# Expert outputs added into the result by accumulating scatters, shared-expert tiles joined and first, the group-pair loop written out, a new order table

## The chip, the cores and the metric

One Trainium2 chip, one of its cores, one launch. The metric is the device time of one execution in microseconds. TensorE (PE), VectorE (DVE), ScalarE (ACT), GpSimd (POOL) and the queue engine SyncE (SP) each run their own program and meet at semaphores.

## What is computed

The reference is a small vision tower over 64 images, each a sequence of 17 tokens (a class token and 16 patches) of width 256, all in float32. Cut to its frame:

```
h = tokens(x) @ W, with a class token in front            # (64, 17, 256)
h = h + attention(layernorm(h))                           # 16 heads
h = h + attention + top-2-of-8 experts (layernorm(h))     # with rotary, layer norms
h = h + gated linear attention with 4 routed memories (layernorm(h))
xt = layernorm(h)                                         # 1088 tokens
scores = softmax(xt @ Wr); topk_w, topk_idx = top_k(scores, 2)
topk_w = topk_w / (topk_w.sum(-1) + 1e-20)
out = sum over the token's 2 experts of topk_w * (silu(xt @ Wg[e]) * (xt @ Wu[e])) @ Wd[e]
shared = (silu(xt @ Sg) * (xt @ Su)) @ Sd
return h + out + shared
```

The change touches the last five lines: the routed experts (8 of them, inner width 512) and the shared one.

## The kernel before

**Tower.** Tokens go through the tower in 10 groups of 7 sequences (119 rows, the last group 17). A group has four parts: `begin`, `front`, `back` and `route`. `all_groups` runs `back` of one group beside `front` of the next; on each engine the steps of the parts are merged by the numbers in the table `PLACES` (a step with the smaller number stands earlier). Groups go in pairs; pairs 0 to 3 are a hardware loop (`Fori`, L250), the last pair is written out. The last pair's `back_last` is merged with four tiles of the shared expert (`shared`, groups 0 to 3).

**Routing rows.** `route` (L1387 on DVE, L1101 on POOL) picks each token's two experts, counts its place in each expert's region with two small matmuls (L771, L772), and POOL scatters the normalized row twice into the DRAM tensor `expert_rows` with indirect DMAs (L1107). Expert number, probability and place stay in the SBUF tile `picked`. The residual stream stays in `h_all`.

**Expert phase.** `expert_phase` starts when all engines have left the tower's block (L1439). Its list `TILE` has 2 shared tiles (groups 4, 5), then 24 routed tiles of 128 rows of one expert each, then 4 shared tiles (groups 6 to 9). For each routed tile SP loads 128 rows of `expert_rows` into one of 4 buffers `xs` (L1507), PE transposes them (L1534, L1535), multiplies by both up weights (L1542, twice 4 records), transposes the inner product (L1559) and multiplies by the down weights (L1569). A shared tile has the up products of L1549 (2 times 16 records) and the down product of L1577. ACT and DVE make the activation between (L1617 to L1629, L1731 to L1739). ACT copies the result to `y` (L1640, two buffers), SP stores it into the DRAM tensor `expert_out` (L1511). A shared tile's result is added to `h_all` by DVE (L1745).

**End.** After the last store of `expert_out`, POOL gathers each token's two rows with 20 indirect DMAs (L1668) at positions that DVE worked out in `weights_and_places` (L1706), DVE weighs and adds them (`weigh`, L1751), and SP stores `h_all` to the result (L1522).

## Time and profile before

| | |
|---|---|
| median of 3 runs | 942.39 us (941.77 to 944.01) |
| profiled execution, its own time | 947.41 us |
| span of its trace | 945.6 us |
| PE busy | 808.0 us (85%) |
| DVE busy | 525.9 us (56%) |
| ACT busy | 361.1 us (38%) |
| POOL busy | 191.0 us (20%) |
| granted TensorE clock, mean | 0.92 of full speed |

The span is the time from the first to the last instruction of the trace; the profiled execution took 1.8 us more than it. Busy shares are means over phases with different limits, so the argument goes by stretch.

### The profile page before, as it was taken

To read this page: it belongs to the slowest core of one execution; us is meant where nothing else is said; L and a number is where in the kernel's file an instruction comes from. 1 tells how busy PE (TensorE), PEld (TensorE's weight loads), DVE (VectorE), ACT (ScalarE), POOL (GpSimd) and SP (SyncE) were. 2 spreads that over 40 slices of the span, in tenths; PEclk is the share of its full clock that TensorE was granted. 3 is DMA by queue.
4 is the path that set the end of the run, shared out by engine and by line. 5 is a ranking of instruction groups with operands and counts; after the bars stand their busy time and mean duration, and the time that the engine had idled before them with its cause. 6 is when DMAs were issued, how large, how long until landed. Compare 5 with 4: busy or idle time off the path is not lost. (4 is left out here: it accounts for less than half of the span.)

```text
span 945.6 us, 17295 instructions
## 1 busy us (share of the span) xinstructions
PE 808.0 (85%) x6378; PEld 583.9 (62%) x6378; DVE 525.9 (56%) x1556; ACT 361.1 (38%) x1000; POOL 191.0 (20%) x238
## 2 busy tenths in 40 slices
PE   5778988978988879889879889879889699999992
PEld 3546757746756747757657667657367565666691
DVE  1346566575576665675665675754645445444434
ACT  1334514514515415425315335234142255555540
POOL 2001312221222222213113114123212100000035
PEclk8798998997999998989979999979799799999995
DMA  9870000001000010000010000020083211111113
GB/s 367 325 235 1 2 1 12 1 12 34 1 11 2 1 44 1 2 11 2 1 44 1 2 11 2 1 78 2 6 338 136 80 35 40 45 49 46 35 49 106
DMA packets 24969, 51.31 MB, mean 54 GB/s; under 512 B 3936, under 2 KB 20896, under 8 KB 23344
## 3 DMA queue, kind: packets, MB, share of 16 engines
q1 hardware_dynamic: 20896, 44.04, 13.0%
q0 software_dynamic: 3840, 4.49, 1.8%
q10 hardware_dynamic: 144, 1.57, 0.5%
q8 instruction: 59, 0.97, 0.4%
q14 instruction: 30, 0.25, 0.1%
HBM read 34.14 MB, written 15.93 MB: 53 GB/s over the span
## 5 line engine op out<-in xcount | busy, mean ns | idle before, releaser
L1542 PE MATMUL ps<-arena,xsT 128*128 x192 | 90.3, 592 | 0.0
L1041 POOL TENSOR_TENSOR rstd<-ve,roots 119x1 f32<-119x1 f32 (+1 forms) x60 | 35.8, 596 | 255.3 <-DVE ve L1126 255.0
L480 PE MATMUL ps<-arena,xT 128*119 128x256 f32 (+1 forms) x240 | 74.2, 437 | 14.3 <-DVE xT L1207 10.6
L597 PE MATMUL ps<-arena,xT 128*119 128x512 f32 (+1 forms) x160 | 83.2, 648 | 0.0
L844 ACT ACTIVATE xT<-ps 128x238 f32<-128x238 f32 x70 | 26.0, 371 | 109.2 <-PE ps L464 108.8
L480 PEld LDWEIGHTS ps<-arena,xT 128*119 128x119 f32 (+1 forms) x240 | 42.6, 199 | 30.0 <-DVE xT L1207 13.4
L1199 DVE TENSOR_REDUCE mxh<-ps 119x4 f32<-119x476 f32 (+1 forms) x80 | 45.5, 604 | 25.9 <-PE ps L551 25.2
L1668 POOL DMA_INDIRECT token_rows<-expert_out,posu x20 | 22.1, 1108 | 170.0 <-DMA expert_out<-y 164.2
L881 ACT ACTIVATE area<-ps,mxh 119x119 f32<-119x119 f32 (+1 forms) x160 | 39.8, 353 | 42.2 <-DVE mxh L1199 42.2
L881 ACT ACTIVATE arena<-ps,mxh 119x119 f32<-119x119 f32 x160 | 42.5, 385 | 27.4 <-DVE mxh L1199 27.4
L1542 PEld LDWEIGHTS ps<-arena,xsT 128*128 128x128 f32 x192 | 34.6, 190 | 24.2 <-issue 23.0
L493 PE MATMUL ps<-xT,arena 128*128 128x119 f32 (+1 forms) x320 | 43.7, 293 | 6.3 <-ACT xT L844 6.3
L493 PEld LDWEIGHTS ps<-xT,arena 128*128 128x128 f32 x320 | 40.4, 204 | 13.4 <-issue 7.7
L1569 PE MATMUL ps<-arena,hmT 128*128 x192 | 45.5, 380 | 1.6 <-DVE xsT L1726 1.6
L1569 PEld LDWEIGHTS ps<-arena,hmT 128*128 128x128 f32 x192 | 36.3, 190 | 16.6 <-issue 12.9
L597 PEld LDWEIGHTS ps<-arena,xT 128*119 128x119 f32 (+1 forms) x160 | 27.5, 188 | 29.6 <-issue 26.3
L1731 DVE SCALAR_TENSOR_TENSOR ex<-ps,ex 128x512 f32<-128x512 f32 (+2 forms) x30 | 20.1, 670 | 41.1 <-ACT ex L1624 41.1
L1617 ACT ACTIVATE ex<-ps 128x512 f32<-128x512 f32 (+2 forms) x30 | 17.4, 580 | 54.4 <-PE ps L1542 34.0
L505 PE MATMUL ps<-arena 128*119 128x256 f32 x120 | 30.4, 407 | 7.1 <-DMA arena<-in_patches 7.1
L1736 DVE TENSOR_TENSOR ex<-ex,ps 128x512 f32<-128x512 f32 (+2 forms) x30 | 20.0, 666 | 20.4 <-ACT ex L1629 20.4
L473 PE MATMUL ps<-arena,xT 128*119 128x96 f32 (+1 forms) x120 | 22.5, 320 | 10.3 <-ACT xT L844 10.3
L473 PEld LDWEIGHTS ps<-arena,xT 128*119 128x119 f32 (+1 forms) x120 | 18.2, 211 | 19.5 <-ACT xT L844 10.1
(323 smaller groups left out, 1783.2 us busy)
## 6 DMA issues: line engine op xcount, KB each, us to landing
arena<-in_experts SPq DMA_DIRECT2D x8, 1536.0 KB, 10.0
expert_rows<-zeros SPq DMA_DIRECT2D x8, 1152.0 KB, 11.7
arena<-in_l SPq DMA_DIRECT2D x1, 3882.0 KB, 27.3
arena<-in_patches SPq DMA_DIRECT2D x10, 357.0 KB, 4.0
xs<-expert_rows SPq DMA_DIRECT2D x24, 128.0 KB, 2.0
expert_out<-y SPq DMA_DIRECT2D x24, 128.0 KB, 1.7
arena<-in_l SPq DMA_DIRECT2D x1, 2789.0 KB, 12.7
arena<-in_l0f SPq DMA_DIRECT2D x1, 2700.0 KB, 18.6
```

The lines of the kernel that those rows point to most:

```text
L473: last = mm(PS[u][:tk, 0, 0:FILL_G], xT[u][:, (at + c) * TOK:(at + c) * TOK + tk], view(C[w], c * n, [1, FILL_G]), start=(c == 0), stop=(c ...
L480: last = mm(PS[u][:tk, bank, 0:n], xT[u][:, (at + c) * TOK:(at + c) * TOK + tk], w[:, c * n:(c + 1) * n], start=(c == 0), stop=(c == KC - 1))
L493: last = mm(PS[u][:, j // 2, (j % 2) * TOK:(j % 2) * TOK + tk], w, xT[u][:, (2 * k + c) * TOK:(2 * k + c) * TOK + tk], start=(c == 0), sto ...
L505: last = mm(PS[u][:TOK, 2, 0:E], xp[u][:, c * TOK:(c + 1) * TOK], C["w_tok"][:, c * E:(c + 1) * E], start=(c == 0), stop=(c == FC - 1))
L597: last = mm(PS[u][:tk, 1 + j % 3, :], xT[u][:, c * TOK:c * TOK + tk], C["w_exp0"][:, c * NE0 * E + j * 512:c * NE0 * E + (j + 1) * 512], s ...
L844: return A(xT[u][:, to * TOK:(to + 2) * TOK], PS[u][:, bank, 0:2 * TOK], ACT.Copy)
L881: last = A(dA[u][:tk, hd * TOK:hd * TOK + tk], PS[u][:tk, hd // 4, (hd % 4) * TOK:(hd % 4) * TOK + tk], ACT.Exp, scale=-1.0, bias=mxh[u][: ...
L1041: G.tensor_tensor(rstd[u][:tk, :], ve[u][:tk, :], roots[:tk, 0:1], ALU.pow).then_inc(rstd_ready[half], 1)
L1199: V.tensor_reduce(mxh[u][:tk, 4 * b:4 * b + 4], view(PS[u][:tk, b, :], 0, [TOK, 4], [1, tk]), AX.X, ALU.min).then_inc(maxed, 1)
L1542: last = mm(PS[u][:, 1 + p, :], xsT[u][:, c * 128:(c + 1) * 128], view(arena[:], e_at + (p * KC + c) * FF, [1, FF]), start=(c == 0), stop= ...
L1569: last = mm(PS[u][:, 0, 256:512], hmT[u][:, c * 128:(c + 1) * 128], view(arena[:], e_at + 2 * KC * FF + c * E, [1, E]), start=(c == 0), st ...
L1668: G.indirect_dma_start(rows[:n, at:at + E], None, y_d, bass.IndirectOffsetOnAxis(posu[:n, k * GROUPS + g:k * GROUPS + g + 1], 0)).then_inc ...
```

## The change

- **Accumulating writes.** `expert_out`, the gathers, `weights_and_places` and `weigh` are gone. SP first stores all of `h_all` to the result. Then, for each tile, POOL adds `y` into the result in DRAM: a direct DMA with an add for a shared tile, an indirect scatter with an add for a routed tile. Before each one POOL waits for the landing of the one before. ACT scales a routed tile's rows by their weights as it copies them to `y`, and before it overwrites a `y` buffer it waits for the landing of the DMA of two tiles before.
- **Marks.** A scattered row is 260 wide instead of 256: behind the 256 values stand two weight marks, the token's row number and its first expert. Rows of a region that no token fills carry a row number past the end of the result, and the scatter skips them. DVE works out a row's weight and number from these marks in `copy_rows`, three small operations for each routed tile. `route` on DVE has four small operations more for each group.
- **Joined shared tiles.** The 612 tokens of groups 4 to 9 are cut into 5 tiles of 122 or 123 rows instead of 6 of 119 (the last of 17). All 5 come first, then the 24 routed tiles.
- **Row buffers outlive the groups.** `xn_row` and `row_u` are kept, so the wait for the last scatters moves from the end of the tower's block (SP) to just ahead of the first `xs` load.
- **Loop written out.** Pairs 0 to 3 are plain code.
- **New numbers in `PLACES`.** Two lines stand here for the table; what they move is shown below.

```diff
@@ PLACES, "pe"
-        "begin_first": (187.2, 519, 573.5, 669.2, 692.6),
+        "begin_first": (165.5, 414, 568.8, 641, 701.5),
...
@@ all_groups
-    with eng.Fori(0, PAIRS - 1) as i:
+    for i in range(PAIRS - 1):
...
@@ tower_kernel, SP
-            sp.wait_ge(pool_ready, 1)
+            sp.wait_ge(pool_ready, 3)
             sp.wait_ge(landed["late"], 32)
             for e in range(NE1):
-                sp.dma_start(xs_d[e * REGION:(e + 1) * REGION, :].rearrange("(p n) e -> p n e", p=128),
-                             view(zeros[:], 0, [0, FULL], [1, E])).then_inc(cleared, 16)
+                sp.dma_start(xs_d[e * REGION:(e + 1) * REGION, :].rearrange("(n p) e -> p n e", p=128),
+                             view(blank[:], 0, [0, FULL], [1, E + MARKS])).then_inc(cleared, 16)
+            sp.dma_start(xs_d[NE1 * REGION:, :], blank[:]).then_inc(cleared, 16)
...
-            for u in UU:
-                sp.wait_ge(scattered[u], PAIRS * 32)
@@ route, DVE
                 dve.wait_ge(counted_rows, nth(i, 0, 1, u))
+                wait()
+                TS(xn_row[u][:, ROW:ROW + 1], xn_row[u][:, ROW:ROW + 1], float(2 * TOK), None, ALU.add)
+                mark(STT(psum[u][:tk, :], pc[u][:tk, 0:1], 1e-20, pc[u][:tk, 1:2], ALU.add, ALU.add))
                 mark(TT(place[u][:tk, :], held[:tk, :], PS[u][:tk, 0, 16:16 + NE1], ALU.add))
                 wait()
-                mark(TT(held[:TOK, :], held[:TOK, :], PS[u][:TOK, 0, 24:24 + NE1], ALU.add))
+                mark(V.reciprocal(rps[u][:tk, :], psum[u][:tk, :]))
+                mark(TT(held[:], held[:], PS[u][:, 0, 24:24 + NE1], ALU.add))
                 mark(TT(chose2, chose2, view(place[u][:tk], 0, [0, 2], by_expert), ALU.mult))
                 wait()
+                TT(xn_row[u][:tk, W1:W1 + 1], pc[u][:tk, 1:2], rps[u][:tk, :], ALU.mult)
+                STT(xn_row[u][:tk, DW:DW + 1], pc[u][:tk, 0:1], pc[u][:tk, 1:2], rps[u][:tk, :], ALU.subtract, ALU.mult)
                 mark(V.tensor_reduce(row_f[u][:tk, :], chose2, AX.X, ALU.add))
                 wait()
-                V.tensor_copy(view(picked[:tk], (2 * i + u) * 6 + 4, [1, 2]), row_f[u][:tk, :])
@@ expert_phase
-    TILE = ([("shared", TAIL_TILES + n) for n in range(LEAD_TILES)] + [("routed", j) for j in range(TILES)]
-            + [("shared", g) for g in range(TAIL_TILES + LEAD_TILES, GROUPS)])
+    FIRST_TOK = TAIL_TILES * TOK
+    SHARED = -(-(B * S - FIRST_TOK) // 128)
+    CUTS = [FIRST_TOK + (B * S - FIRST_TOK) * n // SHARED for n in range(SHARED + 1)]
+    TILE = [("shared", n) for n in range(SHARED)] + [("routed", j) for j in range(TILES)]
@@ expert_phase, SP
             if j >= AHEAD:
-                sp.wait_ge(r_turned, j - AHEAD + 1)
+                sp.wait_ge(row_marked, j - AHEAD + 1)
...
-        def store(j):
-            sp.wait_ge(y_copied, j + 1)
-            sp.dma_start(y_d[j * 128:(j + 1) * 128, :], y[j % 2][:]).then_inc(y_stored[j % 2], 16)
-
+        sp.wait_ge(shared_added, TAIL_TILES)
+        for g in range(GROUPS):
+            sp.dma_start(out_d[g * TOK:g * TOK + rows_of(g), :], h_all[:rows_of(g), g, :]).then_inc(out_stored, 16)
         sp.wait_ge(tables, 1)
+        for u in UU:
+            sp.wait_ge(scattered[u], PAIRS * 32)
         for j in range(AHEAD):
             load(j)
...
@@ expert_phase, ACT, copy_y
             act.wait_ge(downed, t + 1)
-            if j >= 2:
-                act.wait_ge(y_stored[j % 2], j // 2 * 16)
-            A(y[j % 2][:], PS[t % 2][:, 0, 256:512], ACT.Copy).then_inc(y_copied, 1)
+            if t >= 2:
+                act.wait_ge(y_stored[t % 2], t // 2 * 16)
+            if routed(t):
+                act.wait_ge(row_marked, j + 1)
+                A(y[t % 2][:], PS[t % 2][:, 0, 256:512], ACT.Copy, scale=weight[:, j:j + 1]).then_inc(y_copied, 1)
+            else:
+                n = tokens_of(j)[1]
+                A(y[t % 2][:n, :], PS[t % 2][:n, 3, 0:E], ACT.Copy).then_inc(y_copied, 1)
@@ expert_phase, POOL
-        pool.wait_ge(tables, 2)
-        for u in UU:
-            pool.wait_ge(y_stored[u], (TILES - u + 1) // 2 * 16)
-        for g in range(GROUPS):
-            n = rows_of(g)
-            for k in (0, 1):
-                at = (2 * g + k) * E
-                G.indirect_dma_start(rows[:n, at:at + E], None, y_d,
-                                     bass.IndirectOffsetOnAxis(posu[:n, k * GROUPS + g:k * GROUPS + g + 1], 0)).then_inc(fetched[g // 4], 16)
+        pool.wait_ge(out_stored, GROUPS * 16)
+        for t in range(ALL):
+            j = TILE[t][1]
+            pool.wait_ge(y_copied, t + 1)
+            if t:
+                pool.wait_ge(y_stored[(t - 1) % 2], ((t - 1) // 2 + 1) * 16)
+            if is_shared(t):
+                first, n = tokens_of(j)
+                G.dma_start(out_d[first:first + n, :], y[t % 2][:n, :], accum_op=ALU.add).then_inc(y_stored[t % 2], 16)
+            else:
+                G.indirect_dma_start(out_d, bass.IndirectOffsetOnAxis(row_no[:, j:j + 1], 0), y[t % 2][:], None,
+                                     bounds_check=B * S - 1, oob_is_err=False, compute_op=ALU.add).then_inc(y_stored[t % 2], 16)
@@ expert_phase, DVE, copy_rows
-            u = t % 2
-            dve.wait_ge(r_turned, TILE[t][1] + 1)
+            u, j = t % 2, TILE[t][1]
+            x = xs[j % AHEAD]
+            dve.wait_ge(r_turned, j + 1)
             V.tensor_copy(xsT[u][:], PS[u][:, 0, 0:256]).then_inc(r_copied, 1)
+            at = slice(j, j + 1)
+            V.tensor_copy(row_no[:, at], x[:, ROW:ROW + 1])
+            link(STT(first[:, at], x[:, FIRST:FIRST + 1], tno[:, at], x[:, DW:DW + 1], ALU.is_equal, ALU.mult))
+            TT(weight[:, at], first[:, at], x[:, W1:W1 + 1], ALU.add).then_inc(row_marked, 1)
```

What this makes of POOL's program at its end. The rows are POOL's last instructions; `rstd` and `xT_all` belong to the last group of the tower, the branches are the ends and starts of blocks. Before:

```order
L1041 TENSOR_TENSOR rstd<-ve,roots 17x1
L1104 COPY xT_all<-xT 128x2x119
L1107 DMA expert_rows<-xn,row_u 9216x256 x2
L1439 UNCONDITIONAL_BRANCH
L1658 UNCONDITIONAL_BRANCH
L1668 DMA token_rows<-expert_out,posu 119x256 x18
L1668 DMA token_rows<-expert_out,posu 17x256 x2
L258 UNCONDITIONAL_BRANCH
```

After, in the line numbers of the changed kernel:

```order
L1109 COPY xT_all<-xT 128x2x119
L1112 DMA expert_rows<-xn_row,row_u 9344x260 x2
L1449 UNCONDITIONAL_BRANCH
L1666 UNCONDITIONAL_BRANCH
L1677 DMA out_dram<-y 122x256 x2
L1677 DMA out_dram<-y 123x256
L1677 DMA out_dram<-y 122x256
L1677 DMA out_dram<-y 123x256
L1679 DMA out_dram<-y,row_no 1088x256 x24
L260 UNCONDITIONAL_BRANCH
```

The 20 gathers behind everything else are gone; 5 direct and 24 indirect accumulating DMAs stand in their place, one for each tile, spread over the phase.

The end of PE's program, from the down product of the last routed tile but one. L1569 (L1573 after) is the down product of a routed tile, L1559 (L1563) the transpose of the inner product, L1549 and L1577 the shared tiles. Before:

```order
L1549 MATMUL ps<-xT_all,arena 128x119 x8
L1559 MATMUL ps<-pack_route,hm 128x128 x4
L1549 MATMUL ps<-xT_all,arena 128x119 x8
L1569 ISA
L1569 MATMUL ps<-arena,hmT 128x256
...
L1549 MATMUL ps<-xT_all,arena 128x119 x16
L1577 MATMUL ps<-arena,hm 119x256 x4
L1549 MATMUL ps<-xT_all,arena 128x119 x16
L1577 MATMUL ps<-arena,hm 119x256 x4
L1549 MATMUL ps<-xT_all,arena 128x17 x16
L1577 MATMUL ps<-arena,hm 119x256 x4
L1577 MATMUL ps<-arena,hm 17x256 x4
```

After:

```order
L1573 MATMUL ps<-arena,hmT 128x256
L1563 MATMUL ps<-pack_route,hm 128x128 x4
L1573 ISA
L1573 MATMUL ps<-arena,hmT 128x256
L1573 ISA
L1573 MATMUL ps<-arena,hmT 128x256
L1573 ISA
L1573 MATMUL ps<-arena,hmT 128x256
L1573 ISA
L1573 MATMUL ps<-arena,hmT 128x256
L260 UNCONDITIONAL_BRANCH
```

The four shared tiles behind the last routed tile have gone to the front of the phase (three full ones, since six tiles became five), and nothing stands beside the last routed tile's own chain.

## Rows read from the trace of the kernel before

**Rows 1.** The page: span, and busy time of each engine.

```profile
span 945.6 us, 17295 instructions
PE 808.0 (85%) x6378; PEld 583.9 (62%) x6378; DVE 525.9 (56%) x1556; ACT 361.1 (38%) x1000; POOL 191.0 (20%) x238
```

**Rows 2.** Windows: start:end, length, busy (records) by engine, PE clock, DMA share, GB/s.

```profile
850.00:900.00 50.00, 50.00 (x189) 31.04 (x188) 20.44 (x34) 28.18 (x52) 0.00 (x0) 1.00 0.13 40
```

**Rows 3.** Chain that ended last: start, us, what; the end of it.

```profile
901.52 1.78 PE ps L1549 x16
...
907.28 0.39 ACT y L1640
907.70 1.68 DMA expert_out<-y
...
910.32 1.15 POOL token_rows L1668
...
937.18 3.84 DMA token_rows<-expert_out,posu
```

**Rows 4.** The same chain: a shared tile's products, and two routed tiles in a row.

```profile
757.21 1.78 PE ps L1549 x16
758.98 1.73 PE ps L1577 x8
...
828.48 1.72 PE ps L1542 x4
...
834.30 1.72 PE ps L1542 x4
```

**Rows 5.** Timeline, 820 to 833 us: start, us, engine, line, operation, idle before.

```profile
822.05 0.60 ACT L1617 ACTIVATE ex<-ps 128x512 f32<-128x512 f32 x1 [1.33 <-PE ps L1542]
...
826.52 0.69 DVE L1739 TENSOR_TENSOR hm<-ex,ps 128x512 f32<-128x512 f32 x1
```

**Rows 6.** Windows, 797 to 801 us.

```profile
797.00:801.00 4.00, 2.42 (x11) 1.12 (x9) 3.59 (x15) 2.17 (x4) 0.00 (x0) 1.00 0.12 33
```

**Rows 7.** DMA: POOL's queue (packets, MB, share), then issues and median us from issue to landing.

```profile
q0 software_dynamic: 3840, 4.49, 1.8%
...
expert_rows<-xn,row_u POOLq DMA_INDIRECT x20, 3.4
token_rows<-expert_out,posu POOLq DMA_INDIRECT x20, 3.6
```

**Rows 8.** Timeline, 735 to 765 us: the handover between the phases.

```profile
745.08 1.08 POOL L1107 DMA_INDIRECT expert_rows<-xn,row_u  x1 [0.30 <-issue]
745.48 0.42 DVE L1435 TENSOR_TENSOR h_all<-h_all,ps 119x256 f32<-119x256 f32 x1 [2.89 <-PE ps L804]
...
749.21 7.43 PE L1549 MATMUL ps<-xT_all,arena 128*128 128x119 f32 x48 [3.77 <-PEq L1439]
```

**Rows 9.** PE's timeline around a back edge of the loop (212 us) and half a turn later.

```profile
148.80 0.59 PE L464 MATMUL ps<-pack_route,xn 119*128 119x119 f32 x2 [2.09 <-DVE xn L1130]
...
212.95 0.38 PE L546 MATMUL ps<-masks 32*119 32x476 bf16 x1 [1.56 <-issue]
215.75 0.66 PE L546 MATMUL ps<-masks 32*119 32x476 bf16 x3 [2.41 <-issue]
...
218.99 0.66 PE L464 MATMUL ps<-pack_route,xn 119*128 119x119 f32 x2 [1.00 <-DVE xn L1130]
...
286.37 0.42 PE L464 MATMUL ps<-pack_route,xn 119*128 119x119 f32 x2 [2.10 <-DVE xn L1130]
```

**Rows 10.** Windows: the 5 us after that back edge.

```profile
215.00:220.00 5.00, 2.90 (x21) 1.86 (x21) 1.54 (x3) 1.35 (x6) 0.00 (x0) 0.50 0.36 123
```

**Rows 11.** Timeline, 261 to 289 us: DVE's routing steps and what follows them.

```profile
276.78 0.16 DVE L1408 TENSOR_TENSOR place<-held,ps 119x8 f32<-119x8 f32 x1
...
279.00 1.00 DVE L1257 SCALAR_TENSOR_TENSOR area<-ps,cw,area 119x256 f32<-119x256 f32 x2 [0.99 <-PE ps L597]
```

**Rows 12.** Who waited for whom, PE, 70 to 745 us: us in all, times, longest.

```profile
PE ps L464 <- DVE xn L1130: 18.7, 11, 3.4
```

More of the change, by code:

```diff
@@ L46 @@
 QH = SEQS * H1
+MARKS = 4
+DW, W1, ROW, FIRST = range(E, E + MARKS)
 M_PARTS = [range(3 * p, 3 * p + 3) for p in range(CAP // 3)]
@@ L137 @@
+        "shared": (-121.4, -121.4, -121.4, -54.4, -37.3, -8.1, 9.9, 43.2, 47.9, 54.9, 66.8, 166.7),
     },
     "act": {
[L139 to L143 removed]
@@ new lines @@
+        "back": (-217.1, -210.2, -204.5, -166, -154.9, -154.9, -72.9, -1.5, 28.5, 29.4, 58.3, 58.3, 58.5, 60.5, 89.9,
+                 89.9, 102.8, 120.9, 131.6),
+        "begin": (224.3, 402.6),
+        "front": (-494.3, -214.1, -195.6, -191.8, -175.1, -98.9, 37, 66, 92.8, 105, 105, 111, 115.9, 124.8, 130.9, 137,
+                  160.3, 179.6),
+        "route": (165.2, 171.6),
+        "back_mid": (-377.8, -339.4, -296.4, -252.7, -243.7, -202.4, -193.8, -172.7, -148.9, -148.9, -133.4, -111.3,
+                     -104.8, -89.1, -89.1, -89.1, -89.1, -80.2, 23.1),
@@ L169 @@
-        "route_last": (157.1,),
+        "begin_first": (33.5,),
+        "front_first": (-350.7, -256.4, -240.5, -22.7, 75.2, 390.9),
+        "back": (-513, -470.7, -288.3, -264.1, -240.7, -228.2, -207.5, -180.9, -152.8, 29.1),
+        "begin": (-92,),
+        "front": (-423.4, -365.6, -217, -8.4, 83, 197),
+        "route": (69.9,),
+        "back_mid": (-432, -394.1, -380.7, -252.4, -237.4, -232.9, -227.9, -197.3, -108.2, -7.9),
+        "front_last": (-553.5, -419.8, -182.9, -62.1, 109.7, 204.9),
@@ L170 @@
+        "route_mid": (34.9,),
+        "back_last": (-88.9, 4.5, 4.5, 30.5, 48.7, 67.9, 69.6, 69.6, 75.5, 99.5),
+        "route_last": (127.2,),
         "shared": (),
@@ L298, in tower_kernel @@
         h = two("h", [128, E])
-        xn = two("xn", [128, E])
+        xn = [t[:, 0:E] for t in xn_row]
         xa = two("xa", [128, E])
@@ L771, in route @@
                 mm(PS[u][:tk, 0, 16:16 + NE1], C["tri"][:tk, :tk], both[u][:tk, :], start=True, stop=True)
-                mm(PS[u][:TOK, 0, 24:24 + NE1], C["ones"][:tk, :TOK], both[u][:tk, :], start=True, stop=True).then_inc(counted_rows, 1)
+                mm(PS[u][:, 0, 24:24 + NE1], C["ones"][:tk, :], both[u][:tk, :], start=True, stop=True).then_inc(counted_rows, 1)
             def shared():
@@ L1488, in is_shared, with tokens_of @@
         return 0 <= t < ALL and TILE[t][0] == "shared"
-    def shared_until(t):
-        return sum(is_shared(n) for n in range(t + 1))
+    def tokens_of(n):
+        return CUTS[n], CUTS[n + 1] - CUTS[n]
     def inner_of(t, buf):
@@ L1654, in _ @@
                 sigmoid(t + 1)
-            if routed(t):
-                copy_y(t)
+            copy_y(t)
     @block.gpsimd
@@ L1739, in products @@
             TT(inner_of(t, hm[t % 2][:]), e, inner_of(t, PS[t % 2][:, 2, :]), ALU.mult).then_inc(inner, 1)
-        def add_shared(t):
-            g = TILE[t][1]
-            n = rows_of(g)
-            dve.wait_ge(downed, t + 1)
-            TT(h_all[:n, g, :], h_all[:n, g, :], PS[t % 2][:n, 3, 0:E], ALU.add).then_inc(y_added, 1)
-        def weigh(g):
-            n = rows_of(g)
-            dve.wait_ge(fetched[g // 4], 32 * min(4, GROUPS - g // 4 * 4))
-            add = lambda k: STT(h_all[:n, g, :], rows[:n, (2 * g + k) * E:(2 * g + k + 1) * E], wgt[k][:n, g:g + 1], h_all[:n, g, :], ALU.mult, ALU.add)
-            link(add(0))
-            add(1).then_inc(summed, 1)
         for t in (0, 1):
@@ L1862, in _pack_arrays @@
     a["tri"] = (tok[:, None] <= tok[None]).astype(f)
-    a["ones"] = np.ones((TOK, TOK), f)
+    a["ones"] = np.ones((TOK, 128), f)
+    lane = np.arange(128, dtype=f)
+    zero = np.zeros(128, f)
+    marks = [np.stack([zero, zero, B * S + lane, zero], 1)]
+    for u in (0, 1):
+        marks.append(np.stack([zero, zero, lane + (u - 2) * TOK, zero], 1))
+    a["row_marks"] = np.concatenate(marks, 1)
     a["eight"] = row(np.arange(NE1, dtype=f))
```

235 lines of the change are left out of this document (92 added, 143 removed).

## The prediction

> **What bounds the kernel now.** I read the page first, then the windows by stretch, then the chain that ended last, then the timeline at the places that the change touches. PE is busy 808.0 of 945.6 us [rows 1], so PE's own work is most of the time, and what can be won is the work that it need not do and the stretches where it waits or has nothing left to do. The reader is to see three kinds of stretch. In the routed tiles PE is the bound without a gap: 50.00 of 50 us busy at the full clock [rows 2], one tile every 834.30 - 828.48 = 5.82 us [rows 4]. In the tower PE has short waits, the longest of them around the loop's back edge [rows 9]. And at the end PE's work is no bound at all: the chain leaves PE at 907.28, when ACT copies the last routed result, and runs through a store, 20 gathers on POOL, one after the other from 910.32, the last landing at 937.18 + 3.84 = 941.02, and then the weighing and the last store up to 945.6 [rows 1, 3]. The copy ends at 907.67, so 37.9 us follow it. The four shared tiles behind the routed ones are hidden in these 37.9 us, all but the part of the first that stands in the chain at 901.52.
>
> **The end.** Removed: 37.9 us. In their place, after the last copy to `y`, stands one accumulating scatter. Its wake-up is the way from a landing to POOL's next start: 910.32 - (907.70 + 1.68) = 0.94 us [rows 3]; ACT's semaphore in place of a DMA's should be no dearer. From issue to landing a plain scatter takes 3.4 us [rows 7]. The trace has no accumulating DMA, so its price is bounded from both sides: not under the plain scatter's 3.4 us, and not over a gather followed by a scatter without a second issue: the gather takes 3.6 us of which some 1.1 are the issue [rows 3, 7], so 3.4 + 2.5 = 5.9. It writes the same rows and also reads them, within one operation, so I take the middle, 4.65. With 0.5 us to the end of the program (an estimate, the smallest part) the new end is 0.94 + 4.65 + 0.5 = 6.1 us. Gain 31.8; with the bounds 30.5 to 33.0.
>
> **The shared tiles.** Shared tiles ahead of the routed ones go from 2 to 5. One costs PE 1.78 twice and 1.73, 5.29 us [rows 4]; three more cost 15.9. The tiles are 122 or 123 wide instead of 119, 3% on the two up parts of five tiles, 0.5 us. Loss 16.4. Without the joining it would have been four more. ACT's new copies of shared tiles (0.39 us each [rows 3]) take the place of DVE's additions and lie beside PE.
>
> **The last routed tile.** Before, 5.76 us pass from 901.52 to the end of its down product, filled by a shared tile's up parts. After, PE waits for the tile's own chain. From ACT's first step to the end of DVE's last it takes 826.52 + 0.69 - 822.05 = 5.2 us [rows 5]; the first step starts when the first up part is done, 3.9 us before the point that answers to 901.52 (an up product of 1.72, a down product of 1.73 and some 0.4 for a transpose, out of the 0.65 us that a tile has beside its three products [rows 4]). So the inner product is ready 1.3 us behind it, then transpose 0.6, copy 0.6 with its semaphore, down product 1.9 and semaphores 0.2: 4.6 us. Gain 1.2.
>
> **DVE's tables.** `weights_and_places` holds DVE up, and PE is busy only 2.42 of the 4 us from 797 [rows 6]. It goes: gain 1.6. Each routed tile has three small DVE operations more, about 0.2 us each with a link between them, say 0.8 us; DVE is busy 20.44 of 50 us there [rows 2], some 2.4 of 5.82 in a tile, and its copy of the rows has waited more than a microsecond before `lower`. Cost 0 under PE's work.
>
> **The handover.** PE waits 3.77 us before 749.21 while the other engines have ended by 745.90 (DVE) and 746.16 (the second scatter's issue); what is left of the wait is the scatter's landing [rows 8]. 745.08 + 3.4 is 748.5, and PE starts 0.7 later. After, the landing is waited for by SP ahead of its first load, with four more shared tiles to cover it. PE should start about 0.7 us behind 746.16: gain 2.3. SP now has the ten stores of `h_all` ahead of the loads and of the landing wait; the first routed tile is due some 25 us later. If that cover were gone, the landing's 3.4 us and the issue of ten stores would stand in the path.
>
> **The loop.** PE reaches the same step, L464 on `xn`, at 148.80, 218.99 and 286.37 [rows 9]: the half turn with the back edge takes 70.19 us, the one without 67.38. The difference, 2.8 us, shows as idle time with no releaser in front of L546 (1.56 and 2.41) and as PE clock: 0.50 in the window behind the edge, 1.2 of 2.4 GHz, after PE had stood still [rows 9, 10]. There are three back edges and one exit: gain 8.4. Not under 0; not over the two idle times and half of PE's 2.9 us at half clock for each edge, (1.56 + 2.41 + 1.45) x 3 = 16.3. I take the difference of the half turns, since it is measured over the whole turn.
>
> **The routing steps.** Net four small DVE operations for each group at 0.16 us [rows 11], 0.65 us. They stand where DVE then waits 0.99 us for PE's expert product at 279.00 [rows 11], which hides them; without that cover they cost 6.5 us over ten groups. I put 0.8 for the groups where the order lets some through. The table's new order is not to be priced by the diff: PE's dearest wait on DVE in the tower is 18.7 us in 11 times [rows 12], and the new numbers leave those two steps as they were relative to each other. I put 0, with 4 us to either side.
>
> **The sum.** -31.8 + 16.4 - 1.2 - 1.6 - 2.3 - 8.4 + 0.8 = -28.1. The span goes from 945.6 to 917.5, the profiled execution's own time from 947.41 to 919.3, and the median, which is 5.0 us under the profiled execution, from 942.39 to 914.3.
>
> **What decides: POOL's chain.** The sum holds if POOL keeps up. It waits for each accumulating DMA to land before the next, so a tile costs it landing plus wake-up: 4.65 + 0.94 = 5.6 us against PE's 5.82 in a routed tile. By the bounds it is 3.4 + 0.94 = 4.3 to 5.9 + 0.94 = 6.8. When POOL is late, `y` is full, ACT waits in `copy_y`, and behind that copy stand ACT's first step for the next tile but one and so PE's up products. A word of the Trainium skill (Collectives: The Full Stack, on why a reduce-scatter has half the rate of an all-gather) is that an add in a DMA needs two source reads for each write. No row here shows that; by it the moving part of a DMA would double, 3840 packets at 0.018 x 16 x 945.6 / 3840 = 0.07 us each, 8 to an engine, so 0.6 us more than 3.4, and POOL's 4.9 us would stay under PE's.
>
> **The rivals.**
> - **POOL is a little slower than PE**, 5.9 to 6.6 us a tile. For it: the middle of the bounds is only 0.2 us away. Each 0.1 us over 5.82 costs 2.4 us over 24 routed tiles; for the shared tiles the threshold is 5.4. At 6.3 it is 11.5 + 4.5 = 16 us: 930. Range 916 to 939.
> - **A direct accumulating DMA of 122 rows uses few of the 16 DMA engines.** With two engines each would move 61 rows at 0.07 us [rows 7], 4.3 us instead of 0.6, and twice that if the read counts as much: 9 to 13 us for a shared tile in place of 5.6. Five tiles are then 17 to 37 us late, of which the two `y` buffers and the 0.2 us a tile that POOL gains later hide about 12: 919 to 939. Against it: the indirect DMAs of 119 rows land in 3.4 us [rows 7], though 119 is no multiple of 16. The Trainium skill (DMA: Bandwidth & Descriptors, How many engines) states such a rule, the largest number up to 16 that divides the outer size, which is 2 for 122 and 3 for 123, and names an exception for some direct copies from GpSimd with 16 engines at 100 and 127 partitions; no row here shows a direct one.
> - **Slower than before: the accumulating DMA is dear.** The 28.1 us are used up when 24 x (c - 5.82) + 5 x (c - 5.4) reaches 28, at c = 6.7 us; slower by more than 0.3% from c = 6.8, the upper bound: 945. At 7.5 it is 965. For it: an add that must read before it writes has no row here. Against it: it needs more than a whole gather on top of the scatter.
> - **The loop gives nothing**, because the written-out code must be fetched as well: 923. Against it: the written-out last pair from 625 to 745 us has no wait of this kind among PE's.
>
> **How the numbers follow.** This kernel's measurement tells 0.3%, 2.8 us, from no change. As forecast, with the loop's rival in it: 0.64. POOL a little slower: 0.17. Few engines: 0.06. About as before, where the losses of the rivals meet: 0.04. Slower: 0.09. Faster is then 0.87. The forecast's own range is 905 to 924: the cheap scatter and the dear loop bound at one end (-1.2, -8), no loop gain at the other. The range for 8 in 10 adds most of the second and third case: 904 to 931.
>
> **What would show it.** Right: PE busy without a gap through 24 tiles at 5.8 us; five shared tiles ahead; POOL's accumulating DMAs with idle time between a landing and the next `y`; 6 us from the last copy to the end; no wait without a releaser at L546; the half turns all near 67.4 us; PE's wait ahead of the expert phase near 1.5 us. Wrong: ACT's copies to `y` released by a DMA into the result instead of by PE, tiles further apart than 5.9 us, the direct DMAs landing later than the indirect ones, or DVE's marks released later than PE needs them. The step that I trust least is the landing time of the accumulating scatter, taken between 3.4 and 5.9 us.

## The result, and the profile after

The changed kernel took 899.72 us (median of 4 runs, 899.20 to 901.19) against 943.20 us for the kernel before on the same chip: a ratio of 0.9535, 95% interval 0.9503 to 0.9567. Forecast were 914.3 us and a range of 904 to 931, so the sign was right and the size was not: the time lies 4 us under the range. The span of the traced execution went from 945.6 to 897.5 us. Those 48.1 us are 4.6 more than the 43.5 us between the medians, because the execution of the kernel before that was traced (947.41 us) is a long one of its kind: on all chips it took 938.5 to 949.6 us, 12 of them at a mean clock of 0.927 or more up to 944.0, 8 at 0.922 or less from 945.1 on. The table below compares the traced executions and cannot say in which stretch these 4.6 us are.

The page of the changed kernel, beside [rows 1]:

```profile
span 897.5 us, 16676 instructions
PE 784.5 (87%) x6338; PEld 570.1 (64%) x6338; DVE 517.7 (58%) x1623; ACT 363.6 (41%) x1001; POOL 209.4 (23%) x249
```

PE has 40 matmuls less and is 23.5 us less busy. So few records cannot be 23.5 us; the rows below show the clock's part.

To see where the 48.1 us are, I cut both spans at the same steps of the program: PE's first L464 (L467 after) on the normalized rows, the same step eight half turns on, PE's start in the expert phase, and the end of the last copy to `y`.

| stretch | before | after | change | forecast |
|---|---|---|---|---|
| start to first mark | 80.5 | 79.1 | -1.4 | 0 |
| eight half turns of the tower | 544.7 | 520.7 | **-24.0** | -7.6 (loop -8.4, routing steps +0.8) |
| last group, to the expert phase | 124.0 | 121.5 | -2.5 | -2.3 |
| expert phase to the last copy | 158.5 | 171.2 | +12.7 | +13.6 (16.4 - 1.2 - 1.6) |
| last copy to the end | 37.9 | 5.0 | -32.9 | -31.8 |
| sum | 945.6 | 897.5 | -48.1 | -28.1 |

Of the 20 us by which the spans miss the forecast, 16.4 are in the tower. Its eight half turns, windows from mark to mark (columns as in [rows 2]), of the kernel before:

```profile
80.47:625.18 544.71, 474.95 (x4345) 352.01 (x4345) 348.30 (x1097) 211.91 (x656) 131.96 (x161) 0.94 0.04 10
```

and of the changed kernel:

```profile
79.08:599.79 520.71, 462.59 (x4344) 344.11 (x4345) 344.40 (x1130) 210.50 (x655) 130.39 (x161) 0.97 0.04 10
```

The same matmuls (one of the 4345 records is missing in the second row) take 12.4 us less, at a clock of 0.97 instead of 0.94, and PE's idle time (length less busy time) falls from 69.8 to 58.1 us, 11.6 less. Half of the gain is PE's busy time, half is waiting.

The end went as forecast. The last rows of the changed kernel's timeline, one for each engine in the chain:

```profile
890.02 1.99 PE L1573 MATMUL ps<-arena,hmT 128*128 x8 [0.77 <-ACT hmT L1637]
892.05 0.47 ACT L1646 ACTIVATE y<-ps,row_weight 128x256 f32<-128x256 f32 x1 [2.17 <-PE ps L1573]
893.30 1.55 POOL L1679 DMA_INDIRECT out_dram<-y,row_no  x1 [3.24 <-ACT y L1646]
```

From the copy's end at 892.52 the wake-up takes 0.78 us, and 4.2 us after the scatter's start everything has ended: 5.0 in place of the forecast 6.1. Its DMA issues, median us from issue to landing last:

```profile
out_dram<-y,row_no POOLq DMA_INDIRECT x24, 3.7
out_dram<-y POOLq DMA_DIRECT2D x3, 122.0 KB, 3.1
...
out_dram<-y POOLq DMA_DIRECT2D x2, 123.0 KB, 3.0
```

POOL's groups from 715 us on (busy us, mean ns of one, idle time before and its releaser), and a window in the routed tiles:

```profile
L1679 POOL DMA_INDIRECT out_dram<-y,row_no x24 | 37.2, 1550 | 102.5 <-ACT y L1646 102.5
```

```profile
830.00:880.00 50.00, 50.00 (x191) 31.16 (x190) 24.01 (x62) 28.89 (x52) 13.91 (x9) 1.00 0.21 31
```

POOL's step for a routed tile is 3.7 us of landing and some 0.7 of wake-up, 4.4 us. Ahead of each of the 24 scatters it waits for ACT, and ACT's copies wait for PE alone. PE is busy without a gap, as in [rows 2], with 62 DVE operations in the window instead of 34: the marks are hidden.

### The profile page after: what moved, and what is told of

Same layout as the page of the kernel before. It is cut to its first block and busy times, and to the rows that moved or that the text cites. A ratio compares the mean times of both kernels' runs of the same rounds, so it can differ in the third digit from the quotient of the medians.

```text
span 897.5 us, 16676 instructions
## 1 busy us (share of the span) xinstructions
PE 784.5 (87%) x6338; PEld 570.1 (64%) x6338; DVE 517.7 (58%) x1623; ACT 363.6 (41%) x1001; POOL 209.4 (23%) x249
## 5 line engine op out<-in xcount | busy, mean ns | idle before, releaser
L600 PE MATMUL ps<-arena,xT 128*119 128x512 f32 (+1 forms) x160 | 77.7, 611 | 0.0
L483 PEld LDWEIGHTS ps<-arena,xT 128*119 128x119 f32 (+1 forms) x240 | 41.7, 195 | 33.3 <-DVE xT L1212 20.6
L1679 POOL DMA_INDIRECT out_dram<-y,row_no x24 | 37.2, 1550 | 102.5 <-ACT y L1646 102.5
L496 PE MATMUL ps<-xT,arena 128*128 128x119 f32 (+1 forms) x320 | 43.5, 292 | 6.1 <-ACT xT L847 6.1
L1573 PEld LDWEIGHTS ps<-arena,hmT 128*128 128x128 f32 x192 | 36.5, 190 | 15.6 <-issue 12.0
L1573 PE MATMUL ps<-arena,hmT 128*128 x192 | 45.5, 380 | 0.8 <-ACT hmT L1637 0.8
L600 PEld LDWEIGHTS ps<-arena,xT 128*119 128x119 f32 (+1 forms) x160 | 26.1, 177 | 27.9 <-issue 26.8
L1621 ACT ACTIVATE ex<-ps 128x512 f32<-128x512 f32 (+2 forms) x29 | 17.2, 594 | 47.4 <-PE ps L1546 30.0
L1100 POOL TENSOR_TENSOR rs<-mse,roots 119x4 f32<-119x4 f32 (+1 forms) x10 | 10.3, 1033 | 101.1 <-DVE mse L1374 101.1
## 6 DMA issues: line engine op xcount, KB each, us to landing
arena<-in_experts SPq DMA_DIRECT2D x8, 1536.0 KB, 10.2
```

The source lines that it names most:

```text
L483: last = mm(PS[u][:tk, bank, 0:n], xT[u][:, (at + c) * TOK:(at + c) * TOK + tk], w[:, c * n:(c + 1) * n], start=(c == 0), stop=(c == KC - 1))
L496: last = mm(PS[u][:, j // 2, (j % 2) * TOK:(j % 2) * TOK + tk], w, xT[u][:, (2 * k + c) * TOK:(2 * k + c) * TOK + tk], start=(c == 0), sto ...
L600: last = mm(PS[u][:tk, 1 + j % 3, :], xT[u][:, c * TOK:c * TOK + tk], C["w_exp0"][:, c * NE0 * E + j * 512:c * NE0 * E + (j + 1) * 512], s ...
L1573: last = mm(PS[u][:, 0, 256:512], hmT[u][:, c * 128:(c + 1) * 128], view(arena[:], e_at + 2 * KC * FF + c * E, [1, E]), start=(c == 0), st ...
L1679: G.indirect_dma_start(out_d, bass.IndirectOffsetOnAxis(row_no[:, j:j + 1], 0), y[t % 2][:], None, bounds_check=B * S - 1, oob_is_err=Fals ...
```

## The experiments

Each is an edit of the kernel before or of the changed one. A ratio is to the kernel before on the same chip, with its 95% interval. Lengths of a stretch are between the marks above, of the one execution of each kernel that was traced; other differences in us are between medians, where no other source is named, and the changed kernel's 899.72 us was not measured on every chip.

**1. The loop and the order, apart.** `PLACES` and the loop were exchanged one at a time, in both kernels.

```diff
 e1: before, written out        e4: changed, looped (the reverse)
-    with eng.Fori(0, PAIRS - 1) as i:
+    for i in range(PAIRS - 1):
 e2: before, with the new PLACES    e3: changed, with the old PLACES
```

> The kernel before with pairs 0 to 3 written out (SP's loop too) and the old order table; nothing else. The tower became 24.0 us shorter over eight half turns (544.7 to 520.7 us), where 8.4 were forecast. Theory A, the order: writing out saves only the three back edges, 2.8 us each, and the rest is the new table's: about 935 us, half turns without a back edge stay at 67.3 us. Theory B, the loop: waits on register values and their register instructions cost in the whole turn: about 919 us, all half turns near 65 us.

> The kernel before, loop kept, with the new order table alone. Theory A (order): about 943 - 15 = 928 us, half turns without a back edge near 65 us. Theory B (loop): 943 us, no change; a table made for another program may even cost a few us.

> The changed kernel with the old order table. Theory A (order): about 900 + 15 = 915 us. Theory B (loop): 900 us within 3.

> The changed kernel with the hardware loop over pairs 0 to 3 put back (SP's too), new order table kept. Theory A (order): 900 + 8.4 = 908 us. Theory B (loop): 900 + 24 = 924 us.

Measured: e1 928.54 us (0.9816, 0.9763 to 0.9868), e2 936.57 (0.9899, 0.9845 to 0.9953), e3 908.18 (0.9616, 0.9553 to 0.9679), e4 921.12 (0.9749, 0.9702 to 0.9797). Over the eight half turns, with the two kernels of the next part:

| kernel | order, loop | us | PE busy | PE idle | clock |
|---|---|---|---|---|---|
| before | old, loop | 544.7 | 475.0 | 69.8 | 0.94 |
| e2 | new, loop | 542.0 | 475.8 | 66.2 | 0.93 |
| e4 | new, loop | 542.3 | 474.8 | 67.5 | 0.93 |
| e1 | old, written out | 530.7 | 469.0 | 61.7 | 0.95 |
| e3 | old, written out | 528.8 | 467.1 | 61.7 | 0.96 |
| e10 | new, 2 turns of 2 pairs | 528.4 | 467.5 | 60.9 | 0.95 |
| e11 | new, 4 loops of 1 turn | 521.3 | 462.5 | 58.8 | 0.97 |
| changed | new, written out | 520.7 | 462.6 | 58.1 | 0.97 |

Writing the loop out is worth 14.0 us under the old order and 21.6 under the new one; the new order is worth 2.8 us in the loop and 8.1 without it. The other edits together moved the tower by 1.9 us or less (e3 beside e1, e4 beside e2), so these two carry the gain of 24.0.

By these rows they also seem to act together: alone they give 14.0 + 2.8, together some 7 us more. That is not shown. Each row is one execution, the runs of the kernel before on this chip spread over 7.8 us, those of e2 and e3 over 9, and the traced ones of e1 and e2 are the longest of their four. By the ratios of all runs the loop is worth 17.4 us (12 to 22) under the old order and 20.2 (15 to 26) under the new one, the order 9.5 (4 to 15) in the loop and 7.6 (1 to 14) without it: the sum of the two alone, 26.9, is no less than the 24.0 that both gave by the marks. The two effects stand; whether either is larger with the other does not follow. The changed kernel's own row is firm: its tower took 516.9 to 521.5 us in the twelve traces that have its order and no taken back edge.

**2. What in the loop costs.**

```diff
-    for i in range(PAIRS - 1):
 e10
+    with eng.Fori(0, (PAIRS - 1) // 2) as turn:
+        for i in (2 * turn, 2 * turn + 1):
 e11
+    for m in range(PAIRS - 1):
+        with eng.Fori(m, m + 1) as i:
```

> The changed kernel with its four pairs as a loop of two turns with two pairs each: one taken back edge instead of the three of the loop of one pair (921), and none in the changed kernel (900). Waits and addresses come from registers in both loops. Theory, the edge costs (each taken edge stops the engines and leaves PE at the half clock behind it, 21.6 us over three edges = 7.2 each): about 907. Rival, the register waits cost throughout: about 921. Under the theory one half turn of eight is 3 to 4 us over the rest, not three.

> The changed kernel with its four pairs as four hardware loops of one turn each: waits and addresses from registers and loop ends, but no back edge is taken. Theory, the taken edge is what costs (stop of all engines, then PE at the half clock): within 3 us of the changed kernel, 900 to 903, no half turn over 67 us. Rival, entering and leaving a loop costs as much as an edge: four entries, 915 to 925.

Measured: e10 905.90 us (0.9587, 0.9537 to 0.9638), e11 900.10 (0.9540, 0.9511 to 0.9570). Four loops that never go back cost nothing; one edge taken costs 7.7 us of tower (528.4 against 520.7) and 6.2 by the medians, three cost 21.6 and 21.4. It is the taken back edge that costs, 6 to 8 us each in the new order, not waits on registers, nor entering and leaving. PE's timeline of e10 at its one edge:

```profile
339.82 0.38 PE L551 MATMUL ps<-masks 32*119 32x476 bf16 x1 [1.46 <-issue]
342.83 0.66 PE L551 MATMUL ps<-masks 32*119 32x476 bf16 x3 [2.63 <-issue]
342.84 2.23 PE L556 MATMUL ps<-area 32*119 32x238 f32 x16
345.85 0.66 PE L469 MATMUL ps<-pack_route,xn_row 119*128 119x119 f32 x2 [0.77 <-DVE xn_row L1137]
```

and the windows over the same ten microseconds, first of e10, then of the changed kernel, which is 3 to 6 us further in the program there:

```profile
340.00:350.00 10.00, 6.14 (x32) 4.49 (x32) 4.66 (x18) 3.10 (x13) 0.54 (x1) 0.54 0.25 79
```

```profile
340.00:350.00 10.00, 8.90 (x110) 7.42 (x110) 7.12 (x24) 7.89 (x29) 2.29 (x3) 1.00 0.17 65
```

The stop itself is 1.46 + 2.63 = 4.1 us without a releaser. From 335 to 347 us e10's trace has these instruction packets (queue, packets, MB, share), of 16 or 8 KB each:

```profile
q8 instruction: 2, 0.03, 1.1%
q14 instruction: 4, 0.03, 0.8%
```

The changed kernel and e11 have none in that window. The kernel before has 2 and 3 in the twelve microseconds around each of its three edges, and 61 in its eight half turns, where the changed kernel and e11 have 51 and e10 has 58. So code is fetched anew at an edge that is taken, and that would explain why PE stands still for no semaphore. That the fetch is what it waits for was not tried; against it, a stop of all engines that has nothing to do with fetching would look the same on PE.

Behind the stop PE runs at 1.2 of 2.4 GHz to the end of the window, and in ten microseconds gets through 32 matmuls instead of 110. Adding up windows of 1 us, PE is at the half clock for 10.2 us behind each of the three edges of the kernel before, and for 69.9 us of its eight half turns in all; in the changed kernel for 35.5 us. Since PE is idle for part of such time, half of the difference, 17.2 us, bounds what that cost from above; PE's busy time says 12.4. The Trainium skill (Advanced Engine Details and Errata, Control Flow Timing) gives about 108 ns for a compare-and-branch. That is the branch alone: the trace shows 4.1 us of stop at the edge, so its price is not the branch's.

**3. The handover.** e5 puts SP's wait for the scatters back into the tower's block; e6 moves the last group's two scatters to the head of POOL's program in the expert phase.

```diff
 e5
+            for u in UU:
+                sp.wait_ge(scattered[u], PAIRS * 32)
 e6
-                for j in (0, 1):
+                for j in (0, 1) if (u, i) != (1, PAIRS - 1) else ():
...
+        for j in (0, 1):
+            G.indirect_dma_start(xs_d, bass.IndirectOffsetOnAxis(last_at[:LAST_TOK, j:j + 1], 0),
+                                 last_rows[:LAST_TOK, :], None).then_inc(scattered[1], 16)
```

> The changed kernel with SP's wait for the last scatters put back at the end of the tower's block. In the changed kernel the expert phase still starts 4.25 us behind the start of POOL's last scatter (4.13 us in the kernel before). Theory A: the end of POOL's own block waits for its DMAs whatever SP does, so moving the wait was worth nothing: 900 us, same distance of 4.2 us. Theory B (the forecast's): the move was worth 2.3 us and something else is late now: 902 us, distance above 5 us.

> The changed kernel with the last group's two scatters issued by POOL at the start of the expert phase instead of the end of the tower; the loads of rows still wait for them. Theory A (POOL's block end waits for its DMAs): the expert phase starts about 1 us after the last work of PE and DVE instead of 6.2 us: 4 to 5 us shorter, 895 us, and PE's idle time ahead of its first product of the phase near 1.5 us. Theory B: the handover between blocks costs some 4 us by itself: 900 us.

Measured: e5 898.76 us (0.9524, 0.9499 to 0.9549), e6 897.17 (0.9497, 0.9473 to 0.9522). The changed kernel's timeline at the handover, beside [rows 8]:

```profile
715.15 0.42 DVE L1445 TENSOR_TENSOR h_all<-h_all,ps 119x256 f32<-119x256 f32 x1 [0.54 <-PE ps L807]
715.60 1.17 POOL L1112 DMA_INDIRECT expert_rows<-xn_row,row_u  x1 [0.48 <-issue]
717.07 1.07 POOL L1112 DMA_INDIRECT expert_rows<-xn_row,row_u  x1 [0.30 <-issue]
...
721.32 0.97 PE L1553 MATMUL ps<-xT_all,arena 128*128 128x122 f32 x3 [6.20 <-PEq L1449]
```

and e6's:

```profile
715.77 0.42 DVE L1445 TENSOR_TENSOR h_all<-h_all,ps 119x256 f32<-119x256 f32 x1 [0.54 <-PE ps L807]
717.60 4.65 PE L1553 MATMUL ps<-xT_all,arena 128*128 128x122 f32 x25 [1.87 <-PEq L1449]
718.40 1.17 POOL L1670 DMA_INDIRECT expert_rows<-xn_row,row_u  x1 [2.65 <-issue]
```

PE starts 4.25 us after the second scatter in the changed kernel, 4.13 in [rows 8], 4.24 in e5: the same whether anyone in the program waits for the landing or not. With no scatter at the block's end PE starts 1.4 us after DVE's last step, and its stop is 1.87 instead of 6.20 us. So the end of a block waits by itself, with no wait in the program, for scatters that POOL has just issued in it; taking SP's wait out of the block took out nothing. I had expected e6 to be 4 to 5 us shorter. Of the 4.3 us that e6 wins there its span kept 2.1: DVE's last step came 0.6 us later, and the last down product ran at the half clock, 3.50 us against 1.99. By the medians e6 is 1.6 us under e5 on the same chip, and the two sets of times overlap: by themselves they don't show a gain. With one shared tile behind (e15 beside e14, part 5) the same edit is worth 4.8 us.

**4. POOL's chain.** e7 takes the add away from the indirect scatter, so that a row of the result holds one summand instead of the sum; e12 and e13 put two and four memsets ahead of each accumulating DMA.

```diff
 e7
-                                     bounds_check=B * S - 1, oob_is_err=False, compute_op=ALU.add)
+                                     bounds_check=B * S - 1, oob_is_err=False)
 e12 (2), e13 (4)
+            for f in range(2 * t, 2 * t + 2):
+                G.memset(fill[:], 0.0).then_inc(filled, 1)
+                pool.wait_ge(filled, f + 1)
             if is_shared(t):
```

> The changed kernel with the 24 indirect scatters writing without the add, so the result holds one of the summands instead of the sum. Theory A (the add costs little, PE is the bound): time unchanged within 1 us, landing 3.4 us instead of 3.7. Theory B (the add costs a second read, and its issue 0.4 us more): landing near 3.0 us and issue near 1.1 us instead of 1.55; time at most 1 us shorter, all of it behind the last tile.

> The changed kernel with two memsets of 128x512 on POOL (0.53 us each, with a wait on the one before) ahead of each accumulating DMA, behind its waits for y and for the landing before. POOL's step for a tile goes from 4.4 us (landing 3.7, wake-up 0.7) to 5.6 or 5.7, still under PE's 5.82. Theory (POOL's slack is 1.4 us a tile, PE is the bound): only the tail grows by 1.2 us, time +1 to +2 us, about 901. Rival (any delay in POOL's chain comes through, as y has two buffers alone): +24 x 1.2 = 29 us, 929.

> The same with four memsets: POOL's step becomes 4.4 + 4 x 0.6 = 6.8 us, over PE's 5.82. This is the rival of the prediction in which POOL is too slow, with the size of my upper bound. Its formula, 24 x (c - 5.82) + 5 x (c - 5.4), gives 24 + 7 = 31 us less the slack that two buffers hold, and 2.4 us at the tail: 925 to 935, with ACT's copies to y released by DMAs into the result. If POOL's pace never mattered it would be +2.4: 902.

Measured: e7 898.21 us (0.9516, 0.9489 to 0.9542), e12 900.85 (0.9528, 0.9476 to 0.9581), e13 928.27 (0.9831, 0.9778 to 0.9884). e7's POOL group and its DMA issue:

```profile
L1679 POOL DMA_INDIRECT out_dram<-y,row_no x24 | 23.6, 984 | 115.5 <-ACT y L1646 115.5
```

```profile
out_dram<-y,row_no POOLq DMA_INDIRECT x24, 2.4
```

The add costs 1550 - 984 = 566 ns of issue and 1.3 us from issue to landing, 3.7 against 2.4. All of it is hidden under PE but at the tail, and e7's 1.5 us by the medians are not clear of the noise. POOL's queue, in the changed kernel and then in e7:

```profile
q0 software_dynamic: 6096, 5.14, 3.9%
```

```profile
q0 software_dynamic: 3792, 5.14, 2.3%
```

With the add there are 2304 packets more, 96 to a scatter, for the same bytes counted; their time grows by 1.6% of 16 x 897 us, 9.6 us for each scatter or 0.6 on each of 16 engines. Their sizes, from 820 to 880 us of the changed kernel and of e7, say what the 96 are:

```profile
DMA packets 2596, 2.10 MB, mean 35 GB/s; under 512 B 616, under 2 KB 2592, under 8 KB 2592
DMA packets 1540, 2.10 MB, mean 35 GB/s; under 512 B 369, under 2 KB 1265, under 8 KB 1536
```

Without the add 271 packets have 2 to 8 KB, with it none, and in their place there are 1080 more of 512 B to 2 KB. A plain scatter moves 4 KB, four rows, in a packet; with the add each row has one of its own, so 128 take the place of 32. The sentence of the Trainium skill that the prediction used (Collectives: The Full Stack, Part 3, on the two source reads of an add) is not borne out by this count, since the bytes are the same and no second read shows in them. Whether such a read or the smaller packets made their time grow is not separated.

Two memsets and their waits bring POOL's step to PE's 5.82 us. Its timeline in e12:

```profile
798.85 1.55 POOL L1683 DMA_INDIRECT out_dram<-y,row_no  x1 [0.78 <-POOL pool_fill L1677]
802.88 1.11 POOL L1677 MEMSET pool_fill<- 128x512 f32 x2 [2.47 <-DMA out_dram<-y,row_no]
804.77 1.55 POOL L1683 DMA_INDIRECT out_dram<-y,row_no  x1 [0.78 <-POOL pool_fill L1677]
```

That step is 5.92 us, the others of this stretch 5.7 to 5.9, longer than the 5.6 that I had expected. POOL no longer has time to spare: 20 of its waits end with a landing. Over all 24 tiles its pace is still 5.76 us, as in the changed kernel, and the time grows by 1.1 us, about the tail's. Four memsets make it 6.8 to 7.0 us (800.59, 807.37, 814.33), and that costs 28.6 us, where the prediction's formula gives 24 x 1.05 + 5 x 1.47 = 32.6, less what the buffers hold, and 2.3 for the tail. ACT's copies in e13 show the release turned round:

```profile
L1647 ACT ACTIVATE y<-ps,row_weight 128x256 f32<-128x256 f32 x24 | 11.4, 474 | 61.0 <-DMA out_dram<-y,row_no 59.6 <-PE ps L1574 1.4
```

**5. The shared tiles.**

```diff
 e8: 2 ahead, 3 behind
+    TILE = [("shared", n) for n in range(2)] + [("routed", j) for j in range(TILES)] + [("shared", n) for n in range(2, SHARED)]
 e9: six tiles of 119 rows, not joined
+    SHARED = GROUPS - TAIL_TILES
+    CUTS = [min(B * S, FIRST_TOK + TOK * n) for n in range(SHARED + 1)]
 e14: 4 ahead, 1 behind
+    TILE = ([("shared", n) for n in range(SHARED - 1)] + [("routed", j) for j in range(TILES)]
+            + [("shared", SHARED - 1)])
 e15: e14 with e6's late scatters      e16: the changed kernel again
```

> The changed kernel with 2 of the 5 shared tiles ahead of the routed ones and 3 behind, as before. The forecast counted 16.4 us for having them in the chain and 1.2 us back at the last routed tile. Theory A (PE's work is the bound wherever they stand): 899 us, 1.2 us shorter for the last tile, or up to 2 us longer if the first routed tile must wait for tables and rows. Theory B (order matters): more than 4 us off.

> The changed kernel with the shared tiles not joined: tokens of groups 4 to 9 in six tiles of 119 rows (the last of 17) instead of five of 122 or 123. Joining is worth what a shared tile costs PE, 5.3 us by the row of before, less the 0.5 us that wider tiles cost: 4.8 us more, about 904.5, by the theory that PE bounds the phase. Rival: the phase's start is paced by something else (POOL's first accumulating DMA comes late, at 735, for the stores of h_all), then the sixth tile is hidden or costs under 2 us: about 901.

> The changed kernel with four shared tiles ahead and one behind the routed ones. The last routed tile's waits (1.37 and 0.77 us) are filled by the shared tile's up products; the shared tile has one such wait of its own (1.3 us, as where three stood behind), and the last accumulating DMA is a direct one (issue 0.83 instead of 1.55, landing 3.0 instead of 3.7 us). Theory (everything after the handover is PE's chain): 0.9 + 0.7 to 1.0 us less, 1.5 to 2 us under the changed kernel. Rival: four leading tiles do not cover the stores of h_all and the first loads, which were ready at 734.95 where two led; PE would wait, and it comes out equal or slower.

> Both: the last group's two scatters issued at the start of the expert phase (2.5 us under the changed kernel alone) and one shared tile behind. If they are separate ends of the phase the gains add: 3.5 to 4.5 us under the changed kernel, about 896. If the late scatters, which now stand ahead of the loads with one tile less to cover them, hold up the first routed tile, it is no better than either alone.

> The changed kernel again, for the comparison on the same chip: 899 to 901 us.

Measured: e8 906.00 us (0.9598, 0.9572 to 0.9624), e9 906.96 (0.9605, 0.9554 to 0.9657), e14 899.11 (0.9531, 0.9505 to 0.9556), e15 894.28 (0.9475, 0.9447 to 0.9504), e16 899.53 (0.9525, 0.9497 to 0.9552). With two tiles ahead, e8's waits of PE from 715 to 760 us (us, times, longest) show what five cover:

```profile
PE ps L1538 <- DMA xs<-expert_rows: 6.7, 1, 6.7
```

The ten stores of `h_all` stand ahead of the loads on SP, and PE has the first rows at 734.95. That is where I had allowed for 2 us. In e9 39.2 us pass from PE's first shared product to the end of its last, instead of 32.2. The small tile of 17 rows is no cheaper in its up products (1.85 us for 16, as with 119), and the clock is low behind it:

```profile
750.91:756.12 5.21, 5.21 (x14) 3.26 (x14) 0.23 (x1) 0.38 (x1) 0.83 (x1) 0.67 0.10 26
```

So joining is worth 7 us, not the 4.8 that I had expected. That the low clock comes from the narrow tile was not tried. e14 is no clear gain over e16. e15 is: its five times (892.21 to 896.24) all lie under e16's five (897.41 to 900.10) on the same chip, 5.2 us by the medians and 0.6% of the time. It is also 4.8 us under e14, which differs from it by the late scatters alone and has PE's full 6.2 us stop at the handover: here the edit keeps what the handover gives. It is the fastest of the kernels here. The rows of its waits from 712 us on are down to three:

```profile
PE ps L1554 <- PEq L1449: 1.9, 1, 1.9
PE ps L774 <- DVE both L1404: 1.5, 1, 1.5
PE ps L1582 <- DVE hm L1740: 1.2, 1, 1.2
```

## Why the prediction was off, by its own steps

- **The loop: the step that failed.** "I take the difference of the half turns, since it is measured over the whole turn" gave 2.8 us for each edge; by the marks the edge cost 4.7 (14.0 / 3) in the old order and 7.2 (21.6 / 3) in the new, by the ratios 5.8 and 6.7. The comparison needs a half turn that the edge does not touch, and there was none. The mark at 218.99 closes the half turn with the edge, and in the kernel before the next window reads

```profile
218.00:223.00 5.00, 3.55 (x12) 2.79 (x13) 3.06 (x12) 2.96 (x12) 0.00 (x0) 0.50 0.02 5
```

  The half clock of [rows 10] reaches to 223, four us into the half turn that I took for clean. That one was 67.4 us; in e1, written out with the same order, the eight are 65.2 to 67.0, half of them under 66.5. Even the term's upper bound, 16.3, was built from five us of half clock, where 10.2 stand in the trace.
- **The order: put at 0, within 4 us.** It was worth 8.1 us in the written-out tower and 2.8 in the loop by the marks, 7.6 and 9.5 by the ratios (e3, e2). "The new numbers leave those two steps as they were relative to each other" was true of the dearest wait, which stayed at about 20 us in 9 times in both e3 and the changed kernel, and said nothing of the rest. Of the 8.1 us, 4.5 are PE's busy time and 3.6 its idle time, in one execution of each. Which moved steps bring it was not tried, so this cause stays open.
- **The step from the trace to the time.** The median was set 5.0 us under the profiled execution, as in the kernel before. The changed kernel's profiled execution took 899.32 us, 0.4 under its median: the gap belonged to the one execution that was traced, not to the kernel. Between medians 28.1 us were forecast and 43.5 measured, so 15.4 are missing, and not the 20.0 of the spans.
- **The sum of the two.** The bounds of the single terms (-16.3 and -4) came to 20 us against 24 measured for the two. The forecast's own range, 905 to 924, took the one bound and not the other. With the order's bound as well it would have begun at 901, still over 899.72.
- **The handover: 2.3 us that did not exist.** "After, the landing is waited for by SP" was no change, since the block's end waits for it anyway (e5). The row of the table reads -2.5 all the same, but PE's stop before the phase grew from 3.77 to 6.20 us; the gain lies earlier, in the last group's steps, and was not taken apart. That the term's size came out in this row is luck.
- **The end: right.** -32.9 against -31.8. The scatter's 3.7 us to its landing is near the lower bound of 3.4, not the middle that I took, 4.65. That bound was none: it came from the scatters of `expert_rows`, and a plain scatter of `y` lands in 2.4 us (e7).
- **The shared tiles, the last tile and the tables: right in sum,** +12.7 against +13.6. The 0.5 us for wider tiles was wrong: 32 up records take 3.73 us at 119, 122 and 123 columns. The last tile waits 1.37 + 0.77 us for its own chain, as forecast, and takes 4.8 us where 4.6 were forecast.
- **The routing steps** cannot be seen as a cost: with them, and 32 DVE records more, the tower of e3 is 1.9 us shorter than that of e1, which has the same order and no loop either.
- **POOL as the bound, and its threshold:** the mechanism was right, and the two rivals of a slow POOL did not come since its step is 4.4 and not 5.6 us. e12 and e13 fit the threshold where the prediction had it, PE's 5.82 us a tile: a step of 5.7 to 5.9 us costs 1.1 us, one of 6.9 costs 28.6. Nothing between was tried. The direct DMA of 122 rows landed in 3.0 to 3.1 us, sooner than the indirect one. The mean busy share of all 16 DMA engines around one of them, from 738.6 to 743 us in 40 slices of 0.11 us (9 is 90% or more):

```profile
DMA  0000000000000899200699986100000000060000
```

  Two engines of 16 could not fill more than an eighth. So the rule of the Trainium skill (DMA: Bandwidth & Descriptors, How many engines), two engines for 122 rows, is not what happens here; the exception that it names for direct copies from GpSimd fits. Two slips of the sums had no weight: at 5.9 us the formula gives 919 and not 916, and 0.07 us was a mean over packets most of which carry under 512 B, not the price of a row.
- **"The loop gives nothing"** was the wrong way to doubt the term. The written-out kernel fetches less code than the loop, not more: 51 and 29 instruction packets in the whole trace (0.84 and 0.23 MB) against 59 and 30 (0.97 and 0.25 MB).

## What to carry to other kernels

- A stop of PE costs its own length and then the half clock behind it. Before comparing a stretch "with" and one "without" an event, read the granted clock until it is back at 1.00; here it was back 10 us later, behind the mark. A taken back edge of a hardware loop cost 5 to 8 us, and two pairs to a turn already save two thirds of the sum.
- Executions of one kernel can differ by more than the effect that is looked for: the kernel before spread over 11 us, the changed one over 4. Check where the traced execution lies among the timed ones before its stretches are compared.
- A reordered program is a term of its own. Give it a range from a run with the order alone, or carry its bound into the forecast's range.
- A wait at the end of a block is free where POOL's DMAs are outstanding, and moving it is too. Move the DMAs instead, and put work behind the last dependent tile.

## What the runs showed of the chip that I had not expected

- The taken edge: 4.1 us of stop in e10, 10.2 us of half clock behind each edge of the kernel before, instruction packets at each that the written-out code has not, and nothing for a loop of one turn (e11).
- The end of a block waits for scatters that POOL has just issued, 4.13 to 4.25 us from the start of the last issue to PE's start in three kernels, and 1.4 us after DVE's last step where none is issued there (e6).
- An add in an indirect scatter of 128 rows of 1 KB costs 0.57 us of issue and 1.3 us to the landing, with a packet for each row instead of one for four. A direct accumulating DMA of 122 rows issues in 0.83 to 0.99 us (median 0.83) and lands in 3.0 to 3.1.
